# Each token through two of eight experts: lists in DRAM, tiles of 256 rows

## The diff under test

The rows are handled in two halves of 2048. For a half, the front computes x1, the gate and, with products by triangular and all-ones matrices, each row's place in the list of each of its two experts. GpSimd scatters every row twice, with its weight and its number, into lists in DRAM (`slots`, 8 regions of 8 blocks of 256 rows, and 7 spare blocks). Those lists are filled with blank rows (zeros, and a number that is out of bounds) earlier, during the first attention, by DMAs that ScalarE issues. A plan of 23 tiles, made on VectorE, names the expert and the block of each tile; 23 is the most that 2 x 2048 rows in 8 lists can need. A tile loads its 256 rows, turns them, runs one expert on them with weights that VectorE copies to a fixed place, and scatters the scaled output to `pairs` in DRAM, two rows for each row of x. The back reads them from there. The front of the second half runs between the tiles of the first, the back of the first half between the tiles of the second; the front of the first half stands ahead of all tiles and the back of the second half behind them.

```diff
+HALVES = 2
+SLOTS = 256
+REGION = B * L // HALVES
+PER_E = REGION // SLOTS
+TPH = 2 * REGION // SLOTS + E - 1
+BLOCKS = E * PER_E + E - 1
+ROW = D + 2
...
+            "slots": [dram(f"slots{h}", (BLOCKS * SLOTS, ROW)) for h in range(HALVES)],
+            "pairs": dram("pairs", (B * L * 2, D)),
...
+            def blank_slots(part):
+                of = t["slots"][part // 2].rearrange("(q n p) w -> q p n w", q=2, p=P)[part % 2]
+                act.dma_start(of, c["blank"][:, :].unsqueeze(1).to_broadcast(
+                    [P, BLOCKS * SLOTS // P // 2, ROW])).then_inc(c["blanked"], 16)
+
             def step(s, buf, rnd, has_prev, has_next):
+                if causal and s % 3 == 2 and s // 3 < 2 * HALVES:
+                    blank_slots(s // 3)
                 for k in range(NCT):
...
+        NB = 4
...
+        x_in = [sb(f"x_in{i}", [P, J, ROW]) for i in range(NB)]
+        x_hi = [sb(f"x_hi{i}", [D, SLOTS], F32R) for i in range(2)]
+        x_lo = [sb(f"x_lo{i}", [D, SLOTS], F32R) for i in range(2)]
+        w1s = [sb(f"w1s{i}", [D, 2, NF, P], F32R) for i in range(2)]
+        w2s = [sb(f"w2s{i}", [P, WE]) for i in range(2)]
+        hid = [sb(f"hid{i}", [P, NF, SLOTS]) for i in range(2)]
+        y_out = [sb(f"y_out{i}", [P, J, D]) for i in range(NB)]
+        ps_a, ps_x, ps_b = bank("ps_a"), bank("ps_x"), bank("ps_b")
+        ps_t, ps_y, ps_h = bank("ps_t"), bank("ps_y", 2), bank("ps_h", PAIRS)
...
+        TURN, LATE, FRONT_STEPS, BACK_STEPS = 6, 11, 16, 5
+        OPEN_STARTS, FRONT_STARTS = (0, 1, 2, 3), (0, 3, 6, 9)
+        BACK_STARTS, CLOSE_STARTS = (3, 7, 11, 15), (0, 1, 2, 3)
+        OPENING = OPEN_STARTS[-1] + LATE
...
+        def hooks(n):
+
+            h, i = n // TPH, n % TPH
+            front = left_over(n) + [d for g in range(1, HALVES) for d in front_due(n - TPH * (g - 1), g, FRONT_STARTS)]
+            back = back_due(i, h - 1, BACK_STARTS) if h > 0 else []
+            return front, back
...
+            def load_tile(n):
+                h, i = n // TPH, n % TPH
+                if i == 0:
+                    sp.wait_ge(sent[h], 16 * UH * T * 2)
+                    sp.wait_ge(plan_ready, h + 1)
+                if n >= NB:
+                    sp.wait_ge(y_landed[n % NB], 16 * J * (n // NB))
+                row = sp.value_load(plan[0:1, h, 1, i:i + 1], min_val=0, max_val=BLOCKS - 1)
+                sp.dma_start(x_in[n % NB][:, :, :],
+                             slots_d[h][bass.ds(row, 1), :, :, :].rearrange("n p j w -> p (n j) w")).then_inc(
+                                 x_landed[n % NB], 16)
+
+            def load_pairs(v):
+                h = v // UH
+                for i in range(NB):
+                    sp.wait_ge(y_landed[i], 16 * J * len(range(i, (h + 1) * TPH, NB)))
+                wait_from(sp, res_ready, v - UH + 1)
+                sp.dma_start(yk[v % UH][:, :, :, :], pairs_w[v]).then_inc(pair_in[v % UH], 16)
+                if v >= UH:
+                    sp.wait_ge(out_done[v % 2], 16 * (UH // 2))
+                sp.dma_start(xmid[v % UH][:, :, :], xmid_d(v)).then_inc(pair_in[v % UH], 16)
+
...
+            def send(v):
+                if v == 0:
+                    pool.wait_ge(c["blanked"], 16 * 2 * HALVES)
+                    pool.wait_ge(gained, 2)
+                pool.wait_ge(slot_ready, v // NC + 1)
+                pool.wait_ge(xt_ready, 2 * v + 2)
+                for j in range(T):
+                    for k in range(2):
+                        pool.indirect_dma_start(s["slots"][v // UH][:, :],
+                                                bass.IndirectOffsetOnAxis(ap=slot[:, k, v * T + j:v * T + j + 1], axis=0),
+                                                rows[k][:, v * T + j, :], None).then_inc(sent[v // UH], 16)
+
...
+            def scatter(n):
+                pool.wait_ge(y_ready, n + 1)
+                for j in range(J):
+                    pool.indirect_dma_start(
+                        pairs_d[:, :],
+                        bass.IndirectOffsetOnAxis(ap=x_in[n % NB][:, j, ROW - 1:ROW].bitcast(I32), axis=0),
+                        y_out[n % NB][:, j, :], None, bounds_check=2 * B * L - 1,
+                        oob_is_err=False).then_inc(y_landed[n % NB], 16)
+
+            for step in range(OPENING):
+                front(opening(step))
+            for n in range(N):
+                front(hooks(n)[0])
...
+            def stage_w1(n, e):
+                wait_from(dve, h_made, PAIRS * (n - 1))
+                dve.tensor_copy(w1s[n % 2][:, :, :, :].rearrange("p k f q -> p (k f q)"),
+                                w1p[:, bass.ds(e, 1), :, :, :].rearrange("p n k f q -> p (n k f q)")).then_inc(
+                                    w1_staged, 1)
+
+            def stage_w2(n, e):
+                wait_from(dve, y_made, n - 1)
+                wait_from(dve, h_ready, NF * (n - 1))
+                dve.tensor_copy(w2s[n % 2][:, :],
+                                w2[:, bass.ds(e, 1), :].rearrange("p n w -> p (n w)")).then_inc(w2_staged, 1)
+
+            def split(n):
+                dve.wait_ge(xhi_ready, n + 1)
+                dve.tensor_tensor(x_lo[n % 2][:, :], ps_t[:, 0, 0:SLOTS],
+                                  x_hi[n % 2][:, :].bitcast(F32), ALU.subtract).then_inc(xlo_ready, 1)
+
+            def take_y(n):
+                dve.wait_ge(y_made, n + 1)
+                if n >= NB:
+                    dve.wait_ge(y_landed[n % NB], 16 * J * (n // NB))
+                dve.tensor_tensor(y_out[n % NB][:, :, :],
+                                  ps_y[:, n % 2, 0:SLOTS].rearrange("p (j d) -> p j d", j=J),
+                                  x_in[n % NB][:, :, D:D + 1].to_broadcast([P, J, D]), ALU.mult).then_inc(y_ready, 1)
+
...
+            for step in range(OPENING):
+                front(opening(step))
+            dve.wait_ge(plan_ready, 1)
+            dve.wait_ge(w2_in, 32)
+            for n in range(2):
+                e = expert_of(n)
+                stage_w1(n, e)
+                stage_w2(n, e)
+                split(n)
+            for n in range(N):
+                due_front, due_back = hooks(n)
+                nxt = n + 2 < N
+                if nxt:
+                    if (n + 2) % TPH == 0:
+                        dve.wait_ge(plan_ready, (n + 2) // TPH + 1)
+                    e = expert_of(n + 2)
+                    stage_w1(n + 2, e)
+                    split(n + 2)
+                front(due_front)
+                back(due_back)
+                take_y(n)
+                if nxt:
+                    stage_w2(n + 2, e)
+            for step in range(CLOSING):
+                back(closing(step))
 
         @block.scalar
...
+            def turn(n):
+                wait_from(pe, xlo_ready, n)
+                pe.wait_ge(x_landed[n % NB], 16 * (n // NB + 1))
+                for j in range(J):
+                    last = pe.transpose(ps_t[:, 0, j * P:(j + 1) * P], x_in[n % NB][:, j, 0:D], c["ident"][:, :])
+                last.then_inc(x_turned, 1)
+
...
+            def hidden(n):
+                pe.wait_ge(xlo_ready, n + 1)
+                pe.wait_ge(w1_staged, n + 1)
+                hi, lo = w1s[n % 2][:, 0, :, :], w1s[n % 2][:, 1, :, :]
...
+                    if f % 2 == 0:
+                        wait_from(pe, h_ready, NF * (n - 1) + f + 2)
+                    out = ps_h[:, f // 2, f % 2 * SLOTS:(f % 2 + 1) * SLOTS]
+                    for m, (w, x) in enumerate(((hi, x_hi), (lo, x_hi), (hi, x_lo))):
+                        last = pe.matmul(out, w[:, f, :], x[n % 2][:, :], start=m == 0, stop=m == 2)
+                    if f % 2:
+                        last.then_inc(h_made, 1)
...
+            def project(n):
+                pe.wait_ge(w2_staged, n + 1)
+                pe.wait_ge(h_ready, NF * (n + 1))
+                wait_from(pe, y_ready, n - 1)
+                for j in range(J):
                     for f in range(NF):
...
+            for step in range(OPENING):
+                front(opening(step))
+            for n in range(2):
+                turn(n)
+            hidden(0)
+            for n in range(N):
+                if n + 2 < N:
+                    turn(n + 2)
+                if n + 1 < N:
+                    hidden(n + 1)
+                front(hooks(n)[0])
```

More of the change, by code:

```diff
@@ L1621, in experts, with stats @@
         U = B * NC
+        PAIRS = NF // 2
+        UH = U // HALVES
+        BH = B // HALVES
+        N = HALVES * TPH
+        J = SLOTS // P
+        NB = 4
+        WE = NF * D + NF
         wo = sb("wo", [P, D])
         wg = sb("wg", [D, E])
[L1624 to L1627, removed]
+        w1p = c["w1p"]
+        w2 = sb("w2", [P, E, WE])
+        b2 = sb("b2", [NT * E, NT, D])
         vecs = sb("vecs", [P, 5, D])
         bg = sb("bg", [P, E])
+        route = sb("route", [P, ROUTE])
+        earlier = sb("earlier", [P, P])
+        earlier_b = sb("earlier_b", [P, P], BF16)
+        ones_b = sb("ones_b", [P, P], BF16)
```

(285 more changed lines are left out.)

478 lines of the change are left out of this document (195 added, 283 removed).

## The program it belongs to

```python
x1 = _layernorm(x + ao @ Wo + bo, g1, be1)
gate_probs = jax.nn.softmax(x1 @ Wg + bg, axis=-1)
topk_p, topk_i = jax.lax.top_k(gate_probs, 2)
topk_p = topk_p / jnp.sum(topk_p, axis=-1, keepdims=True)
comb = jnp.sum(jax.nn.one_hot(topk_i, 8) * topk_p[..., None], axis=-2)
h = jax.nn.gelu(jnp.einsum('bsd,edf->bsef', x1, W1) + b1, approximate=False)
y = jnp.einsum('bsef,efd->bsed', h, W2) + b2
moe_out = jnp.einsum('bse,bsed->bsd', comb, y)
return _layernorm(x1 + moe_out, g2, be2)      # then normalised again and added to the residual
```

## Baseline

| what | before |
|---|---|
| time, median of 3 | 2299.32 us (2298.32 to 2304.49) |
| the profiled execution, its time | 2306.84 us |
| its span | 2305.0 us |
| TensorE busy (share of the span) | 2005.2 us (87%) |
| VectorE busy | 1598.0 us (69%) |
| ScalarE busy | 1216.7 us (53%) |
| GpSimd busy | 568.0 us (25%) |
| mean granted clock of TensorE | 0.923 |
| first product of the experts' part with Wo starts at | 1831.6 us |

### Profiler output for the unedited kernel

How to read it: one execution, slowest core, us unless ns; L and a number is a source line. 1 busy time by engine, 2 the same in 40 slices (tenths; PEclk the granted TensorE clock), 3 DMA queues, 4 the chain that set the end, 5 groups by cost and what they waited for, 6 DMA issues and landing times. The chain is left out here.

```text
span 2305.0 us, 33709 instructions
## 1 busy us (share of the span) xinstructions
PE 2005.2 (87%) x11746; PEld 1133.9 (49%) x11792; DVE 1598.0 (69%) x3575; ACT 1216.7 (53%) x2210; POOL 568.0 (25%) x589
## 2 busy tenths in 40 slices
PE   5758999999999984736999999999999699999997
PEld 3324544544554533512333333333333289999997
DVE  3468888899899853857888888888888234444443
ACT  2214444444455450112777777777777555555664
POOL 0006687687787781130000000000000000000000
PEclk9759999899999986966999999999999889999999
DMA  6753213213223003651100011001100100000000
GB/s 191 226 156 79 51 47 86 53 47 79 56 51 78 21 19 129 248 203 45 46 24 24 24 36 35 24 24 31 40 24 1 54 10 15 15 15 15 15 10 15
DMA packets 62820, 136.12 MB, mean 59 GB/s; under 512 B 12824, under 2 KB 30592, under 8 KB 62144
## 3 DMA queue, kind: packets, MB, share of 16 engines
q1 hardware_dynamic: 62656, 134.03, 19.6%
HBM read 78.89 MB, written 54.53 MB: 58 GB/s over the span
## 5 line engine op out<-in xcount | busy, mean ns | idle before, releaser
L1254 DVE TENSOR_REDUCE f_part_max<-f_ps_m 128x2 f32<-128x1024 f32 x512 | 602.2, 1219 | 148.6 <-PE f_ps_m L1142 146.0
L1234 ACT ACTIVATE f_probs<-f_ps_s 128x512 f32<-128x512 f32 x1024 | 529.1, 605 | 183.2 <-PE f_ps_s L1171 183.2
L882 ACT ACTIVATE a_probs<-a_ps_s 128x512 f32<-128x512 f32 (+1 forms) x608 | 316.9, 576 | 365.1 <-PE a_ps_s L752 168.6
L612 POOL TENSOR_TENSOR a_sums<-a_sums,a_probs 128x512 f32<-128x512 f32 (+3 forms) x384 | 373.5, 1005 | 5.1 <-ACT a_probs L882 5.1
L1171 PE MATMUL f_ps_s<-f_q,f_k 64*128 64x512 f32 x1024 | 353.5, 473 | 10.3 <-ACT f_probs L1234 6.3
L706 PE MATMUL a_ps_w<-a_one,a_many 96*128 96x512 f32 (+3 forms) x768 | 273.3, 415 | 57.6 <-DVE a_part_max L911 23.8
L1171 PEld LDWEIGHTS f_ps_s<-f_q,f_k 64*128 64x128 f32 x1024 | 142.4, 185 | 337.4 <-ACT f_probs L1234 256.1
L752 PE MATMUL a_ps_s<-a_many,a_one 97*128 97x512 f32 (+1 forms) x608 | 270.2, 466 | 4.9 <-DMA a_many<-a_rows 3.3
L1184 PE MATMUL f_ps_o<-f_probs,f_v 128*32 128x512 f32 x2048 | 273.7, 607 | 0.0
L906 DVE CUSTOM_DVE_ANT_0 a_masked<-a_ps_w,strip_q 128x384 f32<-128x384 f32 (+3 forms) x512 | 224.0, 485 | 33.2 <-PE a_ps_w L706 33.1
L2071 PE MATMUL e_ps_y<-e_w,e_hid 128*128 128x128 f32 x2048 | 239.4, 275 | 0.0
(11 more groups left out here) (184 smaller groups left out, 1941.5 us busy)
## 6 DMA issues: line engine op xcount, KB each, us to landing
a_many<-q1h SPq DMA_DIRECT2D x32, 512.0 KB, 6.6
q1h<-q_hi SPq DMA_DIRECT2D x16, 512.0 KB, 2.7
q1l<-q_lo SPq DMA_DIRECT2D x16, 512.0 KB, 3.9
a_many<-q1l SPq DMA_DIRECT2D x16, 512.0 KB, 8.6
y<-a_y SPq DMA_DIRECT2D x32, 256.0 KB, 2.0
m_y<-y SPq DMA_DIRECT2D x4, 2048.0 KB, 8.0
v<-m_v_ext SPq DMA_DIRECT2D x4, 2048.0 KB, 8.3
f_v<-v SPq DMA_DIRECT2D x16, 512.0 KB, 3.2
```

The source lines that it names most:

```text
L612: eng.tensor_tensor(sums[:, ch, j, lo:HALF], so_far[:, lo:HALF], probs[:, k % NP, j, lo:HALF], ALU.add).then_inc(done, 1)
L882: nc.scalar.activation(probs[:, k % NP, heads, cols], ps_s[:, m % NS, 0:nh * (cols.stop - cols.start)].rearrange("p (j n) -> p j n", j=nh) ...
L1234: nc.scalar.activation(probs[:, n % NP, j, :], ps_s[:, m % NS, :], ACT.Exp, scale=scale).then_inc(exp_done, 1)
L1254: dve.reduce_max(part_max[:, h % 2, i, 2 * pair:2 * pair + 2, kk], ps_m[:, place["max", u] % NW, :, :], AX.X).then_inc(max_taken, 1)
```

## Expected

It took the wait for four input buffers, not TensorE, to bound the tiles: 345 us of tiles, 85 opening, 30 scatter hold-ups and 48 end sum to 508 us against 480, hence 2330 us (2225 to 2430).

## On the chip

Slower: a run takes 1.2% more time than it did.

The kernel after takes 2330.03 us (median of 4 runs, 2324.64 to 2340.94) against 2301.9 us before (4 runs beside it): the ratio is 1.0124, with a 95% interval of 1.0079 to 1.017. It is slower by about 28 us (1.2%). The profiled execution took 2324.64 us, its span is 2322.8 us.

The account below looks back on a forecast made before the run.

Parts of the forecast that it names:

- the part of the experts: From about 1825 us to the kernel's end: forecast at 508 us against 480 us before the change.
- The round: Experts' tiles: chain from output through scaling, two scatters, landing and load to the next output, about 7 us a tile.
- TensorE's work: Per tile, 12 hidden products near 191 ns, 8 output products about 0.23 us, with turns 4.7 us; 216 us in all.
- The clock: TensorE, idle a third of the tiles' time, may be clocked lower; 7.5 us a tile taken, 345 us for 46.
- The opening and the list scatters: Four windows and 32 scatters before the first tile, 85 us; second-half scatters hold GpSimd up twice, some 30 us.
- The end: After the last tile, four windows are normalised, each 9 to 10 us of VectorE; with loads 48 us.
- The blanking: During the first attention, ScalarE issues 19 MB of list blanking in 520-byte packets; may cost it some more, unsized.
- The strongest way to the other side: Scatters of 0.8 us and quick landings give 5.5 us a tile; with shorter opening, near 2215 us; chance of faster 0.34.

## Review

### Why the prediction was right, and where its terms were off

The forecast was 2330 us, slower, and the kernel took 2330.03 us. The mechanism was right, but that close a hit is luck. Its own four runs lie between 2324.64 and 2340.94 us, and of the 28 us between the medians the two traces show only 17.8. Several terms were off and cancelled: the part of the experts was forecast at 508 us and took 498.2, its tiles outside the lumps of list scatters were set too high and the lumps too low.

**The main cause.** Computing 11,776 rows instead of 32,768 took only 79 us off the 441 us of the expert steps, since a tile waits for its buffer and not for an engine, and the opening and the end of the part grew by 64 and 38 us. With four buffers a load may start only once the scatter of the tile four back has landed; the round over scatter, landing, load, turn, hidden and output products is 14 us. TensorE takes the turn of a tile ahead of the outputs of the two tiles before it, so of four buffers two are held in front, and two tiles share the round; with the pauses at the list scatters the outputs came 7.8 us apart. With eight buffers they came 5.5 us apart and the kernel took 2224.5 us, 105.5 us less and 3.3% faster than the kernel before; with three, 14.6 us apart and 2640.7 us (one run). So the lack of buffers is worth more than the whole loss of 28 us.

**The round, forecast at about 7 us a tile.** Right, at 13.97 us for two tiles, though not in each term. Two scatters of 1.3 us and then a landing of 2.6 us were forecast, 5.2 us. The second scatter starts 1.6 us after the first and has landed 2.1 us after its start, which makes 3.7 us, since the time that it holds GpSimd is part of its landing. The load, set at 2.6 us, took 2.2 us, and reading the tile's number took the 0.7 us that it was given without a row. Nothing stood in the forecast for the 0.8 us between the end of the scaling and the first scatter. For the landing, the Trainium skill (DMA: Bandwidth & Descriptors, section on the anatomy of a DMA on the gpsimd path) gives 2.0 us plus the bytes over 436e3 per us, as an estimate 2.15 us for the 64 KB of one scatter; the trace agrees if the start of the scatter's instruction is the start of the count, with 2.3 us in the median.

**TensorE's work, forecast at 4.7 us a tile.** The term that was most off: a product of 256 columns was taken to cost about the 191 ns that the record of its weight load shows. With eight buffers, at nearly full clock (0.94), 12 of them took 1.43 us, 0.12 us each, and a tile needs 1.43 + 1.79 us and a turn, about 3.5 us in all.

**The clock, forecast to add 0.5 us a tile.** Right in kind, too small. Idle between loads, TensorE was granted 0.77 over the tiles, and 1.00 in the expert steps of the kernel before. On the round the hidden products took 2.56 us, where they took 1.43 with eight buffers, the output products 2.72 instead of 1.79 and the turn 0.66 instead of 0.38: 2.3 us a round, 1.2 us a tile. This error and the one before it cancelled: on the round TensorE's work was forecast at 5 us and 1 us more for the clock, and it took 3.6 and 2.3 us. Leaving a third of the hidden products out did not change the time beyond its spread (2326.4 us): in three rounds side by side they took 2.7 us less, and the output products, at a clock of 0.76 instead of 0.78, took 0.85 us more.

**The opening and the list scatters, forecast at 85 us and 30 us.** The opening took 86.2 us. Of these 40.5 us are 32 list scatters that GpSimd issues one after the other. The list scatters of the second half stand between the tiles in two lumps of 16; at each of them the outputs pause for 30 us where a tile otherwise takes 6.8, so the lumps cost 47 us and not 30, and the tiles 6.8 us each and not 7.5. With half of all list scatters left out the first tile came 20 us earlier, the outputs of the first 23 tiles took 17 us less, and the kernel took 2287.9 us, 42 us less. For the tiles with the lumps 375 us were forecast and 361.6 us measured.

**The end, forecast at 48 us.** It took 50.4 us, with 35 us of VectorE: four windows are normalised after the last tile, where the kernel before had one (12.4 us). No run changed this.

**The blanking, named as a possible loss.** It cost nothing that shows. The four DMAs took 34.7 us to land in the median, and the first attention, from its first to its last output product, took 678.6 us (182.3 to 860.9) against 683.6 us before. Why it was 5 us shorter is open.

**The strongest way to the other side,** a tile of 5.5 us, needed scatters of 0.8 us and quick landings. The landings were quicker than forecast, but the scatters came 1.27 us apart at best and TensorE's lower clock lay on the round. The same 5.5 us came with eight buffers, at 2224.5 us.

### What to carry to other kernels

Before cutting the work of an engine, add up the round through which a buffer comes free, with every landing in it, and divide it by the number of tiles that share it, here the buffers less the two tiles whose turn stands ahead on TensorE: if that is more than the engine's work for a tile, the saving is lost, and buffers are worth more than arithmetic. Moving work so that it is skipped also moves what was hidden beside it: here the opening and the end grew by 64 and 38 us, against the roughly 280 us that TensorE's steps might have given (an estimate, 441 us less 46 tiles of 3.5 us). A routed list costs GpSimd one instruction for each 128 rows, here 1.27 us each, and it stands on the path wherever a tile must wait for the whole list, or where a tile's output must wait on GpSimd behind it.

### What the runs showed of the hardware

- An indirect DMA of 128 rows of 520 bytes (lists) or 512 bytes (outputs) holds GpSimd for 0.96 to 0.99 us in the median, and the next one starts 0.30 us after its end; the first of a tile's two outputs, after a pause, holds it for up to 1.36 us. The data have landed 2.3 us after the start of the instruction in the median. Such instructions do not overlap on GpSimd (1.27 us apart), and their landings do.
- The records of weight loads overlap: each is 0.19 us long at full clock, and one 256-column product with its load was done every 0.12 us.
- The granted clock was lower where TensorE had less to do. The same 16 instructions of the output stage took 1.79 us where it was busy (0.94 granted) and mostly 2.4 to 3.1 us behind a wait for a load (0.76 to 0.78 granted over the stretch). With three buffers, at more than half the time idle, the granted clock was 0.66.
- 18.9 MB written to DRAM in packets of 520 bytes from ScalarE's queue, in four DMAs of 34.7 us, left no mark on the attention around them: ScalarE's exponentials were busy for 317.1 us (316.9 before), and the attention took 678.6 us (683.6 before).
